# An LSTM inside a fused kernel: the recurrent product in one fp32 product per gate instead of three f16 products

### What is the reference?

```python
def _L0_cond2_ref(x, h0, Wx, Wh, b):
    xW = jnp.einsum('ntd,dk->ntk', x, Wx) + b
    def step(carry, xw_t):
        prev_h, prev_c = carry
        a = xw_t + prev_h @ Wh                 # (16, 128) @ (128, 512)
        i = jax.nn.sigmoid(a[:, :Hdim])
        f = jax.nn.sigmoid(a[:, Hdim:2 * Hdim])
        o = jax.nn.sigmoid(a[:, 2 * Hdim:3 * Hdim])
        g = jnp.tanh(a[:, 3 * Hdim:])
        next_c = f * prev_c + i * g
        next_h = o * jnp.tanh(next_c)
        return ((next_h, next_c), next_h)
    ...
# h0 is cond_1024, and x is the output of the attention part:
x = x + _L0_attn_ref(_L0_cond_ref(x, cond_1024, ...), ...)
x = x + _L0_ffn_ref(_L0_cond2_ref(x, cond_1024, L0_cond2_Wx, L0_cond2_Wh, L0_cond2_b), ...)
```

### Which lines change?

The recurrent product is taken in fp32, with the fp32 weights wh_sb and with the fp32 h that VectorE writes anyway for the layer behind the LSTM. The tiles wh_hi, wh_lo, h_hi and h_lo are gone, and with them four operations: the cast of Wh on ScalarE and the subtraction on GpSimd (once each), and h_hi and h_lo on VectorE (in each of 127 steps). FILLER and the places of the side work are as before.

```diff
@@ GpSimd, once
-            gp.wait_ge(wh_cast, 1)
-            G.tensor_tensor(wh_lo[:, :], wh_sb[:, :], wh_hi[:, :], ALU.subtract).then_inc(wh_split, 1)
@@ ScalarE, once
-            ac.wait_ge(wh_scaled, 2)
-            A.activation(wh_hi[:, :], wh_sb[:, :], ACT.Copy).then_inc(wh_cast, 1)
@@ TensorE
-            pe.wait_ge(wh_split, 1)
             claim(1)
 
             def recur(t):
-                slot, dst, part = t % BANK_STEPS, (t // BANK_STEPS) % 2, (t + 1) % 2
-
-                def products_of(w, h):
+                slot, dst = t % BANK_STEPS, (t // BANK_STEPS) % 2
+
+                def products_of(w):
                     for g in range(GATES):
                         col = (slot * GATES + g) * B
-                        ins = E.matmul(bank[dst][:, col:col + B], w[:, g * P:(g + 1) * P], h[:, part, :],
+                        ins = E.matmul(bank[dst][:, col:col + B], w[:, g * P:(g + 1) * P], hidden[:, (t - 1) * B:t * B],
                                        start=False, stop=True, skip_group_check=True)
                     return ins
-                pe.wait_ge(hidden_hi, t)
-                products_of(wh_hi, h_hi)
-                products_of(wh_lo, h_hi)
-                pe.wait_ge(hidden_lo, t)
-                products_of(wh_hi, h_lo).then_inc(preact, 1)
+                pe.wait_ge(hidden_f, t)
+                products_of(wh_sb).then_inc(preact, 1)
@@ VectorE, each step
                 v.wait_ge(tanh_done, t + 1)
                 v.wait_ge(o_ready, t + 1)
-                if t < LAST_SLOT:
-                    V.tensor_tensor(h_hi[:, now, :], o_scaled[:, :], tanh_at(t), ALU.mult).then_inc(hidden_hi, 1)
                 hs = hidden[:, t * B:(t + 1) * B]
                 V.tensor_tensor(hs, o_scaled[:, :], tanh_at(t), ALU.mult).then_inc(hidden_f, 1)
                 v.wait_ge(hidden_f, t + 1)
-                if t < LAST_SLOT:
-                    V.tensor_tensor(h_lo[:, now, :], hs, h_hi[:, now, :], ALU.subtract).then_inc(hidden_lo, 1)
```

More of the change, by code:

```diff
@@ L136, in adaln_attention_lstm_ffn @@
         x1T = sb("x1T", [P, S, B], F32)
-        wh_hi = sb("wh_hi", [P, GATES * P], F16)
-        wh_lo = sb("wh_lo", [P, GATES * P], F16)
         bias_g = sb("bias_g", [P, 2, GATES], F32)
@@ L148, in adaln_attention_lstm_ffn @@
         tanh_c = sb("tanh_c", [P, B], F32)
-        h_hi = sb("h_hi", [P, 2, B], F16)
-        h_lo = sb("h_lo", [P, 2, B], F16)
         hidden = sb("hidden", [P, TOK + S // BANK_STEPS], F32)
@@ L303, in adaln_attention_lstm_ffn @@
         wh_cast = sem("wh_cast")
-        wh_split = sem("wh_split")
         wx_scaled = sem("wx_scaled")
@@ L311, in adaln_attention_lstm_ffn @@
         tanh_done = sem("tanh_done")
-        hidden_hi = sem("hidden_hi")
         hidden_f = sem("hidden_f")
-        hidden_lo = sem("hidden_lo")
         hid_maxed = sem("hid_maxed")
```

### What does the profiler show before the change?

How to read it: one execution, slowest core, us unless ns; L and a number is a source line. 1 busy time by engine, 2 the same in 40 slices (tenths; PEclk the granted TensorE clock), 3 DMA queues, 4 the chain that set the end, 5 groups by cost and what they waited for, 6 DMA issues and landing times.

```text
span 305.5 us, 9627 instructions
## 1 busy us (share of the span) xinstructions
PE 266.1 (87%) x3686; PEld 160.1 (52%) x3686; DVE 226.7 (74%) x1095; ACT 170.1 (56%) x540; POOL 46.5 (15%) x97
## 2 busy tenths in 40 slices
PE   6999977989999999899989989989888878787973
PEld 2547845756674666565555665655444344433420
DVE  4797967887887677786886777656656766776995
ACT  6469576756668677677534566545224424225942
POOL 5856240000010000000100000001000000000653
PEclk9999999999999799999995999999979999999999
DMA  4700000000000000000000000000000000000004
GB/s 90 226 2 2 3 0 2 5 2 2 4 2 2 2 3 2 3 3 2 0 2 3 2 2 1 3 2 2 2 1 2 0 2 2 2 0 3 0 0 137
DMA packets 3918, 4.05 MB, mean 13 GB/s; under 512 B 1185, under 2 KB 2721, under 8 KB 3873
## 3 DMA queue, kind: packets, MB, share of 16 engines
q1 hardware_dynamic: 3504, 3.28, 3.9%
q10 hardware_dynamic: 368, 0.16, 0.2%
HBM read 2.40 MB, written 1.05 MB: 11 GB/s over the span
## 4 chain that ended last, share of the span: by engine, by line
PE 47%; DVE 30%; ACT 15%; issue 6%; DMA 1%; ACTq 0%; DVEq 0%
PE bank L1467 16%; PE bank L1531 7%; DVE h_hi L2048 5%; DVE gates_sb L2042 5%; DVE prod L2039 5%; ACT gates_sb L1012 5%; ACT tanh_c L1017 4%; PE bank L1347 3%; DVE neg_max L1810 3%; ACT bank L1017 2%; PE bank L1204 2%; PE bank L1265 2%; DVE h_lo L2053 1%; DMA w_nat<-w_qkv 1%; PE bank L1301 1%
## 5 line engine op out<-in xcount | busy, mean ns | idle before, releaser
L1531 PE MATMUL bank<-ident_b,zero_w 128*128 128x512 bf16 x266 | 80.2, 395 | 0.0
L1012 ACT ACTIVATE gates_sb<-bank 128x64 f32<-128x64 f32 x128 | 28.6, 223 | 65.9 <-PE bank L1467 64.2
L1467 PEld LDWEIGHTS bank<-h_hi,wh_hi 128*128 128x128 f16 x508 | 23.5, 97 | 74.1 <-DVE h_hi L2048 67.7
L1467 PE MATMUL bank<-h_hi,wh_hi 128*128 128x16 f16 x508 | 32.8, 173 | 24.0 <-DVE h_hi L2048 22.7
L2039 DVE SCALAR_TENSOR_TENSOR prod<-gates_sb 128x32 f32<-128x32 f32 x128 | 24.2, 189 | 26.8 <-ACT gates_sb L1012 22.3
L1467 PE MATMUL bank<-h_lo,wh_hi 128*128 128x16 f16 x508 | 32.5, 172 | 0.2 <-DVE h_lo L2053 0.2
L1017 ACT ACTIVATE tanh_c<-gates_sb 128x16 f32<-128x16 f32 x88 | 19.0, 216 | 23.7 <-DVE gates_sb L2042 20.7
L1467 PE MATMUL bank<-h_hi,wh_lo 128*128 128x16 f16 x508 | 31.0, 169 | 0.0
L1531 PEld LDWEIGHTS bank<-ident_b,zero_w 128*128 128x128 bf16 x266 | 21.2, 99 | 18.2 <-issue 9.1
L2048 DVE TENSOR_TENSOR h_hi<-o_scaled,tanh_c 128x16 f16<-128x16 f32 x88 | 15.4, 175 | 17.1 <-ACT tanh_c L1017 16.7
L815 ACT ACTIVATE probs<-bank,gain_max 128x512 f32<-128x512 f32 (+1 forms) x40 | 26.9, 672 | 1.2 <-PE bank L1213 0.8
(11 more groups left out here) (272 smaller groups left out, 507.9 us busy)
## 6 DMA issues: line engine op xcount, KB each, us to landing
xT_sb<-xT SPq DMA_DIRECT2D x4, 256.0 KB, 4.6
outT<-probs SPq DMA_DIRECT2D x3, 256.0 KB, 2.5
wh_sb<-Wh SPq DMA_DIRECT2D x1, 256.0 KB, 2.9
wx_sb<-Wx SPq DMA_DIRECT2D x1, 256.0 KB, 4.7
outT<-probs SPq DMA_DIRECT2D x2, 128.0 KB, 3.1
ffn_nat<-w_down SPq DMA_DIRECT2D x1, 176.0 KB, 3.0
ffn_nat<-w_gate SPq DMA_DIRECT2D x1, 128.0 KB, 3.4
ffn_nat<-w_up SPq DMA_DIRECT2D x1, 128.0 KB, 3.0
```

The lines of the kernel that those rows point to most:

```text
L1012: A.activation(gates_sb[:, now, 0:GATES * B], bank[(t // BANK_STEPS) % 2][:, slot:slot + GATES * B], ACT.Tanh, scale=scale).then_inc(gates ...
L1467: ins = E.matmul(bank[dst][:, col:col + B], w[:, g * P:(g + 1) * P], h[:, part, :], start=False, stop=True, skip_group_check=True)
L1531: E.matmul(bank[1 - ((t + 1) // BANK_STEPS) % 2][:, :], zero_w[:, :], ident_b[:, :].unsqueeze(1).broadcast_to([P, 4, P]), start=False, sto ...
```

### How long did it take before?

| what | us |
|---|---|
| median of 3 runs (lowest, highest) | 305.51 (304.43, 306.51) |
| the profiled execution, its own time | 307.37 |
| its span in the profile | 305.5 |
| TensorE (PE) busy, of the span | 266.1 (87%) |
| VectorE (DVE) busy | 226.7 (74%) |
| ScalarE (ACT) busy | 170.1 (56%) |
| GpSimd (POOL) busy | 46.5 (15%) |
| granted TensorE clock, mean | 0.975 of full |
| chain that ended last, shares by engine | PE 47%, DVE 30%, ACT 15%, issue 6% |
| the same by line | PE L1467 16%, PE L1531 7%, DVE L2048 5%, DVE L1810 3% |

### What was predicted before the run?

The prediction took the recurrence, one closed cycle per step with no overlap, as the bound. It summed 305.5 us + 65 for the longer product - 5 for side work hidden behind it to about 366 us, 8 times in 10 between 354 and 376.

### What happened to the run time?

Change in run time: +68.5%.

| what | before | after |
|---|---|---|
| median of 4 runs, us (lowest, highest) | 305.75 (304.43, 306.51) | 522.96 (514.07, 530.46) |
| the profiled execution, its own time | 307.37 | 515.56 |
| its span | 305.5 | 513.7 |
| mean granted TensorE clock | 0.975 | 0.594 |
| PE busy, of the span | 266.1 (87%) | 495.8 (97%) |

The changed kernel takes 1.685 times as long (95% interval 1.675 to 1.695). The two runs at 530 us are left out of this ratio; their mean clock was lower still, 0.566 and 0.565, against 0.594 and 0.600 in the other two.

A forecast was written before the change was run, and what follows sets the result against it.

The forecast's parts named there:

- The product's length lies on the path in nearly every step: Recurrence: TensorE's loads waited for h 85 times in about 100 steps, the tanh of the gates for the product 91.
- each step grows by 0.51 us, 65 us in all: Recurrent product: fp32 takes 1.06 us instead of 0.55 in each step that waits for h, over 127 steps.
- VectorE's two operations that make the f16 halves of h give nothing back directly: VectorE in each step: about 0.17 us each, said to lie behind the h that now releases TensorE, so no direct gain.
- the product's shadow: VectorE and ScalarE during the longer product: of some 9 us of score maxima, 4 to 5 us were to be hidden.
- the sum: Whole kernel: 305.5 + 65 - 5, about 366 us.
- the prediction speaks of eight: Recurrent product in each step: the change was said to remove eight short matmuls and the wait for h_lo.
- the recurrence 222 us: Recurrence: said to hold some 222 of the 305.5 us, as one closed cycle per step.
- TensorE's side work and zero matmuls stand between product and h as before: TensorE in each step: side work and filler were to keep their place between product and h; no size given.

### Why was the prediction wrong?

The prediction said 366 us with a range of 354 to 376, and 0.98 for slower. The direction came, the size did not: 523 us, a ratio of 1.685 (1.675 to 1.695).

The main cause is TensorE's clock. In the changed kernel the granted clock is 0.53 of full between 46 and 485 us, the time of the recurrence, where the kernel before had 0.97. With the fp32 products widened from 16 to 64 columns, and no instruction added or taken away, the clock was 0.97 to 1.00 and the time 373.5 us. With two more zero matmuls a step it was 0.971 and 393.4 us. So of the some 210 us lost by the ratio, about 68 are the longer product (373.5 - 305.2) and some 140 are the half clock.

The half clock does not come from fp32 as such: two kernels with the fp32 product in every step had the full clock, and the kernel with the f16 products fell to a mean clock of 0.773 and 326.3 us when it merely had one zero matmul less a step, 151 instead of 266. Nor does it come from a TensorE that is always busy: without any zero matmuls TensorE had gaps of 1.18 us and the clock stayed at half. The clock rose with what else was streamed through TensorE, in this direction but not in proportion, as is told below under what stays open.

Point by point:

- The product's length lies on the path in nearly every step, and each step grows by 0.51 us, 65 us in all. Right, as far as full clock goes. In the one longer full-clock stretch of the changed kernel the product took 1.06 us and the step 2.27 us against 1.72; the run with 64 columns gave 68 us for the whole kernel.
- VectorE's two operations that make the f16 halves of h give nothing back directly. Held: VectorE's busy time fell from 226.7 to 204.8 us, and the step at full clock still grew by 0.55 us. The reason given was not quite right: the f16 h stood ahead of the fp32 h, not behind it, and the fp32 h took its place. From the start of that operation to the product it is 0.23 us in both kernels.
- Another 4 to 5 us of side work were to go into the product's shadow. They do not show: 68 us came where 65 - 5 = 60 were forecast. The wider product is 0.04 us longer than the one of 16 columns, 5 us in 127 steps, which leaves 63. No run separates that term.
- The step that failed is the one that was never written as a step: the sum took the 1.06 us of the one fp32 product ahead of the recurrence, where the clock was full, as its length in all 127 steps. The clock was taken as given. At half clock the eight fp32 matmuls span 1.80 us, a step without much side work took 3.07 us, and those bound by TensorE took more; the mean of all steps is about 3.5 us.
- The f16 product is twelve matmuls a step, and all twelve go; the prediction speaks of eight. Its sum does not use that count. It also gave the recurrence 222 us, ending at 268; the last recurrent product of the kernel before starts at 277.3 us. That does not enter the sum either.
- A sign to see it by was there. 266 matmuls with zero weights or zero values that add nothing to the result, placed step by step, suggest that they are there for their effect on TensorE. And the kernel before loses its full clock three times, around 101, 161 and 226 us, the first two behind a gap of 0.76 us ahead of a recurrent product. The change replaced twelve matmuls of 16 columns in 0.55 us by eight of 16 columns in 1.06 us and left the zero matmuls as they were.
- TensorE's side work and zero matmuls stand between product and h as before. In place, yes, but they last longer at half clock: the zero matmuls 610 ns in the mean instead of 395, and two in a row span 1.06 us instead of 0.59. In light steps they still fit into the wait: without any of them such a step took the same 3.07 us, and the kernel 491.6 us at the same half clock.

The Trainium skill says, on the page "TensorE: Matmul & The Clock Gate", section "What's actually happening", that the throttled clock is the default state and that activity releases it. The run with two more zero matmuls agrees in its direction: more work, clock from 0.594 to 0.971. The busy share that the profile shows does not follow the clock, though: the changed kernel shows TensorE 97% busy at a mean clock of 0.594, and the run with 64 columns 89% busy at 0.971.

The same page of the Trainium skill, section "Weight-path perf modes — Fast Weight Load (FWL) and DoubleRow", names a fast weight load for 128 weights that are not fp32. The trace agrees that fp32 is the slower one: eight fp32 loads span 0.97 us, and twenty f16 matmuls with a load each follow one another in 0.64 us.

What stays open is what exactly the clock follows. Three findings bear on it.

- A plain sum of columns does not order the runs. One more zero matmul a step adds 512 columns and left the mean clock at 0.652; the wider fp32 products add 384 and had 0.971 to 0.996.
- The kernel before with twenty more short f16 matmuls of 16 columns in each step, 32 in all, kept a mean clock of 0.876 (387.3 us), far more than the 0.594 of the eight fp32 ones at the same step length. It streams more columns in that time. But at half clock twenty of its short matmuls also span 0.68 us instead of 0.64, where the eight fp32 ones go from 1.06 to 1.80. That the half clock stretches the fp32 step, and so thins out its stream further and holds itself, would fit the long stays at half clock; it was not tested.
- The first fall, at about 49 us, came in the changed kernel and not in the run with two more zero matmuls a step, though both had sent the same matmuls up to there. So a single fall is partly chance. What sets the two traces apart is how often the clock fell and how long it stayed down: once for some 20 us with the two more, and for 68, 41 and 300 us without them.

### What carries over to other kernels?

- Before a duration is carried from one place to another, read the granted clock of both, and ask whether the change thins out what TensorE streams. A product that is longer can cost twice: 68 us for its length here, and some 140 for the clock.
- Matmuls that add nothing to the result may be there for the clock: with 115 of 266 taken out, this kernel went from 306 to 326 us before any other change. They are fitted to the step's length: after a change that stretches the step they have to be fitted anew, and a little more may not help (one more a step: 526 us; two more: 393 us).
- An engine that is busy all the time, and first in the chain, is not for that reason short of time for its work: with more matmuls to do, TensorE let the kernel end some 120 us earlier.

### What did the runs show of the hardware?

- Busy share and granted clock parted: 97% busy at a mean clock of 0.594 (the changed kernel), 96% at 0.971 (two more zero matmuls a step), 87% at 0.575 (none of them), and 87% at 0.975 (the kernel before).
- Streaming 64 instead of 16 columns through an fp32 matmul with 128x128 weights cost next to nothing at full clock: eight spanned 1.10 us instead of 1.06. Their weight loads span 0.97 us in both.
- At half clock the eight fp32 weight loads took 1.78 us, 1.8 times the 0.97 us of full clock, and the matmuls with them 1.80 us instead of 1.06. Twenty f16 matmuls of 16 columns, with a load each, took 0.68 us instead of 0.64.
